# Another order of the last stage of a graph-attention layer on eight cores

### Which function is being tuned?

```python
# x: 8192 x 128 float32; adj: 8192 x 8192 int32, 0 or 1; W: 128 x 128; a: 256
def gnn(h, adj, W, a):
    Wh = h @ W
    s_key = Wh @ a[:128]
    s_qry = Wh @ a[128:]
    e = leaky_relu(s_qry[:, None] + s_key[None, :], negative_slope=0.2)
    scores = where(adj > 0, e, -1e9)
    attention = softmax(scores, axis=1)
    return elu(attention @ Wh)

def reference(x, adj, W, a):
    return layernorm(x + gnn(x, adj, W, a), axis=-1)      # eps 1e-5
```

### What does the change do?

The work of every engine is the same; its order in the tail is another. On DVE the sums of the units 0 and 1 stand between the last steps of weights: sums(0) after step 60, sums(1) after step 61. On PE the transposes and projections of the units 0 and 1 stand among the products of the last four steps, and the products of tiles 4 and 5 alternate. DVE's and ACT's steps of the units are interleaved anew, and ACT normalises tile by tile, with a semaphore increment for each tile; the store of a unit waits for all its tiles.

```diff
--- before.py
+++ after.py
@@ -38,6 +38,7 @@
 
 BY_TILE = 4
 LAST_TILES = (4, 5, 6, 7)
+SUMS_AFTER = {NB - 4: 0, NB - 3: 1}
 UNITS = [(0, 2), (2, 4), (4, 6), (6, 7), (7, 8)]
 
 LAST_PLACE = [(0, 0), (0, 1), (1, 0), (1, 1), (0, 0), (0, 1), (1, 0), (2, 0)]
@@ -270,7 +271,7 @@
 
             rows = out.rearrange("(p t) d -> p t d", t=T)
             for n, (lo, hi) in enumerate(UNITS):
-                sp.wait_ge(s_o[n], 1)
+                sp.wait_ge(s_o[n], hi - lo)
                 sp.dma_start(rows[:, lo:hi, :], o[:, lo:hi, :]).then_inc(s_out, 16)
             sp.wait_ge(s_out, 16 * NU)
 
@@ -474,31 +475,33 @@
                 act.wait_ge(s_ln, n + 1)
                 nc.scalar.activation(rstd[:, lo:hi], ln_var[:, lo:hi], ACT.Exp, scale=-0.5).then_inc(s_rstd, 1)
 
-            def normalise_unit(n):
+            def normalise_tile(n, k):
                 lo, hi = UNITS[n]
                 act.wait_ge(s_shift, n + 1)
-                for t in range(lo, hi):
-                    last = nc.scalar.activation(o[:, t, :], y[:, t, :], ACT.Identity, scale=rstd[:, t:t + 1],
-                                                bias=shift[:, t:t + 1])
-                last.then_inc(s_o[n], 1)
+                t = lo + k
+                nc.scalar.activation(o[:, t, :], y[:, t, :], ACT.Identity, scale=rstd[:, t:t + 1],
+                                     bias=shift[:, t:t + 1]).then_inc(s_o[n], 1)
 
             copy_transposed(0)
             copy_transposed(1)
             exp_h(0)
             exp_h(1)
+            inverse_deviation(0)
             copy_transposed(2)
+            normalise_tile(0, 0)
+            inverse_deviation(1)
+            normalise_tile(0, 1)
+            exp_h(2)
             copy_transposed(3)
-            inverse_deviation(0)
-            inverse_deviation(1)
-            exp_h(2)
+            normalise_tile(1, 0)
+            normalise_tile(1, 1)
             copy_transposed(4)
-            normalise_unit(0)
+            exp_h(3)
             inverse_deviation(2)
-            exp_h(3)
-            normalise_unit(1)
+            exp_h(4)
+            normalise_tile(2, 0)
             inverse_deviation(3)
-            exp_h(4)
-            normalise_unit(2)
+            normalise_tile(2, 1)
             inverse_deviation(4)
 
         @block.vector
@@ -569,6 +572,18 @@
                 elif i > 0:
                     dve.wait_ge(s_mask_half, HALVED.index(i))
                 weights(i, half * HQ, half * HQ + HQ).then_inc((s_wts_half, s_wts)[half], 1)
+
+            def sums(n):
+                lo, hi = UNITS[n]
+                dve.wait_ge(s_acc, n + 1)
+                if n == 0:
+                    dve.wait_ge(s_base, 1)
+                at, bank, k = place(NC - 1, lo)
+                new = at[:, bank, k * E:(k + hi - lo) * E].rearrange("p (t e) -> p t e", e=E)
+                nc.vector.tensor_tensor(s[:, lo:hi, :], merged[:, lo:hi, :], new, ALU.add)\
+                    .then_inc(s_s, 1)
+                dve.wait_ge(s_s, n + 1)
+                nc.vector.reciprocal(rden[:, lo:hi], s[:, lo:hi, D]).then_inc(s_rd, 1)
 
             score(0)
             score(1)
@@ -609,18 +624,8 @@
                     score(k)
                 if i in ARGS_AFTER:
                     exponents(ARGS_AFTER[i])
-
-            def sums(n):
-                lo, hi = UNITS[n]
-                dve.wait_ge(s_acc, n + 1)
-                if n == 0:
-                    dve.wait_ge(s_base, 1)
-                at, bank, k = place(NC - 1, lo)
-                new = at[:, bank, k * E:(k + hi - lo) * E].rearrange("p (t e) -> p t e", e=E)
-                nc.vector.tensor_tensor(s[:, lo:hi, :], merged[:, lo:hi, :], new, ALU.add)\
-                    .then_inc(s_s, 1)
-                dve.wait_ge(s_s, n + 1)
-                nc.vector.reciprocal(rden[:, lo:hi], s[:, lo:hi, D]).then_inc(s_rd, 1)
+                if i in SUMS_AFTER:
+                    sums(SUMS_AFTER[i])
 
             def scale_h(n):
 
@@ -681,40 +686,38 @@
                 last.then_inc(s_o[n], 1)
 
 
-            sums(0)
-            sums(1)
-            sums(2)
             scale_h(0)
+            scale_h(1)
             positive(0)
-            scale_h(1)
             positive(1)
-            sums(3)
             residual(0)
             residual(1)
             statistics(0)
+            sums(2)
+            variance(0)
             statistics(1)
-            variance(0)
             variance(1)
             shift_unit(0)
+            sums(3)
+            scale_h(2)
             shift_unit(1)
-            scale_h(2)
             positive(2)
+            residual(2)
             sums(4)
-            residual(2)
+            scale_h(3)
             statistics(2)
+            positive(3)
             variance(2)
-            scale_h(3)
-            positive(3)
+            residual(3)
+            scale_h(4)
+            statistics(3)
             shift_unit(2)
-            residual(3)
-            statistics(3)
+            positive(4)
             variance(3)
-            scale_h(4)
-            positive(4)
-            normalise(3)
             residual(4)
             statistics(4)
             variance(4)
+            normalise(3)
             normalise(4)
 
         @block.tensor
@@ -838,17 +841,22 @@
                 return last
 
             first, second, third, fourth = LAST_TILES
-            products_of(first, 0, 8)
             transposes(0)
             transposes(1)
-            products_of(second, 0, 8).then_inc(s_acc, 1)
+            products_of(first, 0, 2)
+            products_of(second, 0, 2)
             project(0)
             project(1)
-            products_of(third, 0, 6)
+            products_of(first, 2, 6)
+            products_of(second, 2, 6)
+            products_of(first, 6, 8)
+            products_of(second, 6, 8).then_inc(s_acc, 1)
+            products_of(third, 0, 4)
             transposes(2)
-            products_of(third, 6, 8).then_inc(s_acc, 1)
-            products_of(fourth, 0, 4)
+            products_of(third, 4, 8).then_inc(s_acc, 1)
+            products_of(fourth, 0, 2)
             project(2)
+            products_of(fourth, 2, 4)
             transposes(3)
             products_of(fourth, 4, 8).then_inc(s_acc, 1)
             project(3)
```

### What does the profiler show before the change?

One profiled execution on the slowest core, in us unless ns is written; L12 is line 12 of the kernel. 1 busy time (PEld: TensorE's weight loads), 2 busy tenths in 40 slices (PEclk: granted clock), 3 DMA queues, 4 the chain that ended last, 5 costly groups with the idle time before them and its releaser, 6 DMA issues.

```text
span 146.9 us, 3224 instructions; the slowest of 8 cores (144.7 to 146.9 us)
## 1 busy us (share of the span) xinstructions
PE 132.3 (90%) x1104; PEld 127.6 (87%) x1104; DVE 117.9 (80%) x276; ACT 106.9 (73%) x239; POOL 53.4 (36%) x45
## 2 busy tenths in 40 slices
PE   7988999999999999999998999999799999899410
PEld 7858989999999998999997999999799999789300
DVE  0679899699997976995968998786998689948782
ACT  3357687687899676888947898965999996513492
POOL 2000004200197933084952056972139994000000
PEclk9999999999999999999999999999999999999985
DMA  4799999999999999999999999999999992000022
GB/s 141 190 293 325 325 286 312 348 337 323 340 326 319 304 297 325 316 308 337 343 317 340 325 318 322 306 314 313 336 322 322 300 334 98 6 0 2 4 69 74
DMA packets 12545, 38.62 MB, mean 263 GB/s; under 512 B 1392, under 2 KB 2288, under 8 KB 12528
## 3 DMA queue, kind: packets, MB, share of 16 engines
q1 hardware_dynamic: 12384, 38.15, 81.5%
q10 hardware_dynamic: 144, 0.26, 0.6%
HBM read 37.88 MB, written 0.52 MB: 261 GB/s over the span
## 4 chain that ended last, share of the span: by engine, by line
DMA 37%; DVE 8%; PE 4%; ACT 4%; issue 3%; SPq 0%; ACTq 0%; DVEq 0%
DMA adj<-adjT 37%; DVE wts L561 3%; PE acc_b L738 3%; ACT mask L398 2%; DVE stats L658 1%; DVE wts L553 1%; ACT ln_var L473 1%; DVE x_all L651 1%; PE acc_a L807 1%; ACT x_all L481 1%; PE acc_a L797 1%; DVE x_all L643 0%; DVE x_all L679 0%; DVE z_all L620 0%; ACT rstd L475 0%
## 5 line engine op out<-in xcount | busy, mean ns | idle before, releaser
L398 ACT ACTIVATE mask<-adj 128x512 bf16<-128x512 int32 (+1 forms) x114 | 70.9, 666 | 20.8 <-DMA adj<-adjT 20.4
L553 DVE SCALAR_TENSOR_TENSOR wts<-r_ps,u,mask 128x512 f32<-128x512 f32 x104 | 72.0, 744 | 13.4 <-ACT mask L398 12.9
L738 PE MATMUL acc_b<-z_all,wts 128*128 128x129 f32 x608 | 71.6, 276 | 3.2 <-ACT z_all L415 1.3
L738 PEld LDWEIGHTS acc_b<-z_all,wts 128*128 128x128 f32 x608 | 69.4, 192 | 4.6 <-issue 2.7
L738 PE MATMUL acc_a<-z_all,wts 128*128 128x129 f32 x416 | 49.1, 277 | 1.3 <-ACT z_all L415 0.5
L738 PEld LDWEIGHTS acc_a<-z_all,wts 128*128 128x128 f32 x416 | 47.4, 192 | 2.7 <-ACT z_all L415 1.5
L415 ACT ACTIVATE z_all<-x_all,z_all 128x128 f32<-128x128 f32 x64 | 24.3, 388 | 0.0
L305 POOL TENSOR_TENSOR x_acc<-x_acc,x_all 128x512 f32<-128x512 f32 x14 | 17.9, 1279 | 16.5 <-DVE b_arg L547 15.7
L561 DVE SCALAR_TENSOR_TENSOR wts<-r_ps,u,mask 128x512 f32<-128x512 f32 x24 | 16.5, 744 | 2.2 <-ACT mask L398 1.7
L314 POOL TENSOR_TENSOR dot<-x_all,k_key 128x512 f32<-128x512 f32 x9 | 11.5, 1280 | 11.4 <-DVE sk L523 11.4
L324 POOL TENSOR_TENSOR z_all<-z_all,f 128x1032 f32<-128x1032 f32 x5 | 9.5, 1906 | 13.4 <-DVE b_arg L547 13.3
(11 more groups left out here) (71 smaller groups left out, 63.8 us busy)
## 6 DMA issues: line engine op xcount, KB each, us to landing
adj<-adjT SPq DMA_DIRECT2D x64, 512.0 KB, 18.3
x_all<-x SPq DMA_DIRECT2D x15, 256.0 KB, 17.5
out<-x_all SPq DMA_DIRECT2D x3, 128.0 KB, 1.8
x_all<-x ACTq DMA_DIRECT2D x1, 256.0 KB, 3.0
out<-x_all SPq DMA_DIRECT2D x2, 64.0 KB, 1.9
wa_t<-WTa SPq DMA_DIRECT2D x1, 65.0 KB, 2.7
w_in<-W SPq DMA_DIRECT2D x1, 64.0 KB, 18.2
```

The lines of the kernel that those rows point to most:

```text
L398: return nc.scalar.activation(mask[:, i % MASK_SLOTS, lo:hi], adj[:, i % ADJ_SLOTS, lo:hi], ACT.Relu, scale=OPEN)
L553: return nc.vector.scalar_tensor_tensor(out=wts[:, i % W_SLOTS, lo:hi], in0=r[:, lo:hi], scalar=u[:, i:i + 1], in1=mask[:, i % MASK_SLOTS, ...
L738: return nc.tensor.matmul(acc(c, t), lhs, z_all[:, j, :], start=j == START[c] and place(c, t)[2] == 0, stop=j == END[c] - 1, skip_group_ch ...
```

### How long did it take before?

| | before |
|---|---|
| time, median of 2 runs | 148.21 us |
| the profiled execution: its time | 148.77 us |
| its span, slowest core (core 3) | 146.9 us (all cores: 144.7 to 146.9) |
| PE busy | 132.3 us (90%) |
| DVE busy | 117.9 us (80%) |
| ACT busy | 106.9 us (73%) |
| POOL busy | 53.4 us (36%) |
| granted TensorE clock, mean of a core | 0.974 to 0.985 |

### Faster or slower?

The edit saved 2.9% of the run time.

| | before | after |
|---|---|---|
| time, median | 148.02 us (10 runs) | 143.53 us (11 runs, 143.14 to 145.0) |
| ratio, 95% interval | | 0.971 (0.968 to 0.974) |
| profiled execution: time, span | 148.77, 146.9 us | 143.71, 141.9 us (cores 140.4 to 141.9) |
| DVE, from the end of the last weights to the end of the last normalising | 16.05 us | 10.90 us |
| the same on the other cores | 16.03 to 16.06 us | 10.89 to 10.92 us |

The account below looks back on a forecast made before the run. The prediction took the adjacency stream and VectorE, then VectorE's tail, as the bound: 16.13 us less moved sums and waits gives 12.5 after weights at 129.87, ending 2.4 us earlier; 148.2 becomes 145.8 us, range 144.8 to 147.4.

Parts of the forecast that it names:

- the wait of 2.12 us: VectorE's wait for TensorE before the sums of unit 2: claimed to be filled with units 0 and 1, saving 2.12 us.
- VectorE sets the end of the tail: After the last weights: VectorE, later than TensorE from unit 2's sums on, was claimed to hold the tail, ending at 144.76 us.
- the early sums make the last weights 1.16 us later and TensorE doesn't feel it: Before the last two weight steps: two sums and reciprocals delay the weights to 129.87 us; TensorE has other work meanwhile.
- the argument for a slower kernel: TensorE waits for the later last weights, VectorE's saved wait returns before later units: 149.4 us; slower by over 2%, chance 0.03.
- the last wait, 0.60 us for ScalarE: VectorE's last wait in the tail: normalising unit 3, 0.35 us, was claimed to fill part, leaving 0.25 us.
- the smaller waits are taken as they were: VectorE's tail after the last weights: unnamed waits kept unchanged, leaving 12.5 us after 129.87 and an end at 142.4.
- faster by over 2%: The whole kernel's time: the outcome of a gain above 2%, given chance 0.24, against 0.73 for within 2%.

### Why was the prediction right in kind and too small?

**Main cause.** The change is faster because VectorE, which sets the end, needs 10.90 us instead of 16.04 us from its last weights to its last normalising, while those weights come 1.07 us later: 4.1 us by the traces, 4.5 us by the medians (148.02 to 143.53). On the slowest cores the 5.1 us of this stretch are the sums of units 0 and 1, which moved out of it (1.05 us), the wait of 2.12 us for TensorE before the sums of unit 2, 0.70 us of other waits, 1.16 us of short gaps between VectorE's steps, and 0.1 us of shorter steps. It takes all three parts. In runs on one chip the new order on VectorE and ScalarE alone gave 0.9%, the early sums with TensorE's order alone 0.7%, and the new orders without the early sums nothing; the early sums and the new order on VectorE without TensorE's order cost 0.5%. In the last two TensorE's clock fell on some cores, but the cores where it didn't also have 14.6 and 14.5 us in the stretch, not 10.9. The early sums and TensorE's order bring unit 0's scaling from 3.7 us behind the last weights to right behind them, and only the new order on VectorE uses that, since the old one takes the sums of unit 2 first and waits 2.2 us for them. The whole change run again on a second chip gave 2.0% (1.4 to 2.7%), with the same 10.90 us in the trace on seven of eight cores.

**That VectorE sets the end of the tail: right.** Its last instruction came last in both kernels, and its waits fell from 4.0 to 1.2 us.

**That the early sums make the last weights 1.16 us later and TensorE doesn't feel it: right.** It was 1.05 to 1.07 us. From the first transposes to its last product, at 135.28 us, the view of waits shows no wait of TensorE on the slowest core, where the argument for a slower kernel had it stand before the last weights.

**That the wait of 2.12 us goes: right.** The scaling of unit 0 follows the last weights with no gap.

**That of the last wait, 0.60 us for ScalarE, 0.25 us is left, as the normalising of unit 3 fills the rest: too much.** 0.46 us is left. The normalising of unit 3 takes away 0.24 us, since it overlaps its neighbour, and ScalarE starts its logarithm for the last unit about 0.12 us later than before, as it now normalises a tile of unit 2 just ahead of it:

```profile
138.43 0.48 ACT L482 ACTIVATE x_all<-x_all,shift,rstd 128x128 f32<-128x128 f32 x1
138.81 0.28 ACT L474 ACTIVATE ln_var<-mean_var,eps 128x1 f32<-128x1 f32 x1
```

**The term "the smaller waits are taken as they were", 12.5 us of VectorE's time after the last weights: wrong.** It was 10.90 us, 1.6 us less, and this is the step that failed: the forecast carried all that it didn't name over from the old order, and gave the new order of the steps no price. 1.16 us of the 1.6 are the short gaps, and most of that is dependence between neighbours. A VectorE instruction that needs the result of the one before starts some 35 ns after that one's record ends; an independent one starts some 84 ns before it ends. The rows after have both: the reciprocal that follows its sum starts at 131.56 where the sum ends at 131.53, while that sum itself, at 131.12, starts 0.08 us before the end of the statistics (130.72 + 0.48). Before, 16 steps of the stretch were such dependent neighbours, 2 of them in the moved sums; after there are 6. Eight fewer, at 0.12 us, are about 0.95 us; the other 0.2 us are delays of under 0.12 us before single steps. Another 0.35 us is waits that the forecast had kept: 0.59 us for the products of tile 6 and 0.47 and 0.26 us for ScalarE's rstd went, 0.41 and 0.34 us for TensorE came, and 0.21 us more of the last wait stayed. The last 0.1 us is small change: steps that ran a little shorter, and 0.08 us that the forecast's sum has twice, as it counts from the start of the first sum, 128.63 us, and sets it behind weights that end at 128.71. With dependent steps put side by side again in an otherwise unchanged kernel the stretch went from 10.90 to 13.17 us, about 1.2 us of it by ten pairs, counted at 0.12 us each, and the rest by waits, some of which that edit made by its own placing of the last sums; the time went from 144.34 to 145.51 us.

The Trainium skill, VectorE: DVE Perf Modes, section "The DRAIN you can't avoid", says of a chain of eight copies that a semaphore after each took no more time than one after the last alone. The traces here differ: where a step waits for the result of the one just ahead, it starts 0.12 us later than an independent one, and the measurement decides.

**The range and the chances.** 144.8 to 147.4 us left out 143.53, and "faster by over 2%", which came, had been given 0.24. The sum kept every wait that it didn't name, and I used it as the middle. It is no bound either, as waits can also grow: with the early sums but TensorE's old order VectorE stood up to 5.2 us for TensorE.

**What stays open.** The traces give 4.1 us, the comparison of 10 and 11 runs 4.3 us (3.9 to 4.8) and the later one on the second chip 3.0 us (2.1 to 3.9), by their ratios. The arrival of the last blocks differs by some us between cores and executions (the last mask ended between 124.0 and 127.1 us in four of the profiled executions), and I have not shown that this is all of the difference. The whole change was not timed beside the first four part orders, so that the parts don't add up rests on the stretches in the traces. The normalising tile by tile was never run apart from the order it belongs to.

### What carries over to other kernels?

In a tail of short steps, count the neighbours that depend on each other, not only the named waits: in this kernel each cost 0.12 us beside instructions of 0.2 to 0.4 us, and taking another unit's step in between made that free. Parts of a reordering across engines may be worth little one by one: work made ready early pays only if the engine on the path takes it next, so test all parts together before dropping one. And an order that makes TensorE stand still risks more than the wait: here 1.6 us more on the cores whose clock fell.

### What was not expected of the hardware?

Equal waits of TensorE had unequal ends. With its new order and late sums it stood 2.4 us on all eight cores of one execution, and on six the clock fell at its end or behind it; core 2 went on at a granted clock of 1.00, core 5 fell to 0.50, the lower of the two levels (1.2 and 2.4 GHz), in the stretch from 128 to 130 us, and eight matmuls took 1.93 us instead of 1.06. With the early sums and TensorE's old order four cores of eight fell after waits of 1.0 and 0.6 us with products between, and their tails were 1.65 us longer, the others' not. The Trainium skill, TensorE: Matmul & The Clock Gate, Part 1, tells of a gate with two states, half and full rate, set by how busy the engine has been; the rows agree as to the two levels. In the kernel after, TensorE's only waits behind 121 us on the slowest core are 0.4 and 0.2 us, after its last product.

The mean clock of a core, 0.974 to 0.985 before and 0.990 to 0.995 after, is not part of the gain. In both profiled executions every core's clock stays at 1.00 until TensorE's last product, at 137.09 and 135.28 us on the slowest cores, and falls only behind it. The table by stretches shows it, before (core 3) and then after (core 4): from and to, length, busy us of PE, of its weight loads, of DVE, ACT and POOL, then the granted clock, the share of DMA and GB/s:

```profile
128.70:137.00 8.30, 8.14 (x72) 8.08 (x73) 5.38 (x23) 2.26 (x7) 0.00 (x0) 1.00 0.01 3
137.00:144.80 7.80, 1.13 (x6) 0.56 (x5) 5.92 (x25) 5.61 (x20) 0.00 (x0) 0.84 0.14 46
```
```profile
128.80:135.30 6.50, 6.50 (x61) 6.50 (x59) 5.52 (x24) 3.72 (x13) 0.00 (x0) 1.00 0.07 24
135.30:139.80 4.50, 1.02 (x5) 0.44 (x4) 3.83 (x19) 3.21 (x12) 0.00 (x0) 0.96 0.09 31
```
